# Input stage of a fused training kernel: group order 0, 1, 3, 2, the epsilons on other engines, small work spread over the first slots

### What is the reference?

```python
x = x + attn_a(layernorm(x), ...)      # the part below: 2048 tokens of width 128
x = x + ffn(layernorm(x), ...)         # 8 experts, top 2
x = x + attn_b(layernorm(x), ...)      # 16 heads, block-causal mask
x = x + ffn(layernorm(x), ...)

# attn_a
q, k, v = split(xn @ qkv_w + qkv_b)
q = q / (norm(q, per head of 8) + 1e-06) * qn_scale + qn_bias
k = k / (norm(k, per head of 8) + 1e-06) * kn_scale + kn_bias
theta = {gate, val: 128 x 512, proj: 512 x 128}
loss = mean((swish(k @ gate) * (k @ val) @ proj - v) ** 2)
for _ in range(2):                     # two training steps
    theta = theta - 0.1 * newton_schulz(grad(loss)(theta))
o = swish(q @ gate) * (q @ val) @ proj @ proj_w + proj_b
```

### What does the change do?

The groups go through the statistics in the order 0, 1, 3, 2. Statistics and their aggregation become two functions, so that VectorE can put other work between them; group 1 is now normalized by VectorE, group 3 by GpSimd (before: 1 by GpSimd, 2 by ScalarE, 3 by VectorE), and group 2 by VectorE. Loads are issued in another order. The layer norm's epsilon becomes the bias of ScalarE's square root; the 1e-6 of the lengths is added by ScalarE for group 0 and the query, by GpSimd for groups 1 to 3. The bias matmul of a projection is issued ahead of the wait for `xT`. The second transpose of group 0 is made twice, into two banks, and VectorE makes `kT` from one while ScalarE makes `kTh` from the other. Fewer keep-warm matmuls are issued. In the slots: `low_T` of groups 2 and 3 goes from slots 2 and 3 to 3 and 4, `projl` from slot 0 to 1, `kT` of group 1 from slot 1 to 0, the rows of group 0 from 1 to 2, value tile 1 goes to VectorE in slot 2, value tile 2 from slot 2 to 4, and `projT` is copied by VectorE in slot 0.

```diff
@@ loads
         load_x(0)
         load_x(1)
         sp.dma_start(self.w[:, :], k.a["qkv_w"]).then_inc(f["w"], 16)
+        load_x(3)
+        sp.dma_start(k.gv[:, 0:HID], k.a["ttt_gate"]).then_inc(f["gv"], 16)
         load_x(2)
-        load_x(3)
+        sp.dma_start(k.gv[:, HID:2 * HID], k.a["ttt_val"]).then_inc(f["gv2"], 16)
...
@@ on_pool, pool_in_slot
-        self.norm(pool, 1)
+        self.norm(pool, 3)
+        self.guard_beside(pool, 1)
...
+        self.guard_beside(pool, 2)
+        self.guard_beside(pool, 3)
...
-            pool.wait_ge(f["projh"], 1)
-            pool.tensor_tensor(flat(k.projl[:, :, :]), flat(k.proj[:, :, :]), flat(k.projh[:, :, :]).bitcast(F32), ALU.subtract).then_inc(f["projl"], 1)
-        elif s in (1, 2, 3):
-            self.low_T(pool, s)
+        elif s in (1, 3, 4):
+            self.low_T(pool, {1: 1, 3: 2, 4: 3}[s])
+            if s == 1:
+                pool.wait_ge(f["projh"], 1)
+                pool.tensor_tensor(flat(k.projl[:, :, :]), flat(k.proj[:, :, :]), flat(k.projh[:, :, :]).bitcast(F32), ALU.subtract).then_inc(f["projl"], 1)
@@ norm_root, guard, guard_beside
-        act.activation(k.rstd[:, self.rows(g)], k.guarded[:, self.rows(g)], ACT.Sqrt).then_inc(self.s["dev"], 1)
+        act.activation(k.rstd[:, self.rows(g)], k.moments[:, self.rows(g), 1], ACT.Sqrt, bias=self.eps[:, :]).then_inc(self.s["dev"], 1)
...
+    def guard(self, act, i):
+        act.wait_ge(self.s["len"], i + 1)
+        act.activation(self.ssq[:, i, :], self.ssq[:, i, :], ACT.Identity, bias=self.tiny[:, :]).then_inc(self.s["rt"], 1)
+
+    def guard_beside(self, pool, i):
+        pool.wait_ge(self.s["len"], i + 1)
+        pool.wait_ge(self.s["rt"], i)
+        pool.tensor_scalar(self.ssq[:, i, :], self.ssq[:, i, :], 1e-6, 0.0, ALU.add, ALU.add).then_inc(self.s["rt"], 1)
@@ on_scalar, from the first key copy on
         self.keep_xT(act, 0)
         self.norm_root(act, 1)
-        self.norm_root(act, 2)
+        self.high_weights(act, 0, "gv")
         self.square(act, 0)
-        act.wait_ge(f["gv"], 16)
-        act.activation(k.gvh[:, 0:HID], k.gv[:, 0:HID], ACT.Copy).then_inc(f["gvh"], 1)
-        self.norm_shifted(act, 2)
         self.norm_root(act, 3)
         self.keep_xT(act, 1)
+        self.norm_root(act, 2)
+        self.length(act, 0)
+        self.guard(act, 0)
+        self.square(act, 1)
         self.keep_xT(act, 2)
-        self.square(act, 1)
-        self.length(act, 0)
+        self.length(act, 1)
+        self.keep_xT(act, 3)
+        self.high_weights(act, 1, "gv2")
+        self.square(act, 2)
         act.wait_ge(f["pT"], 1)
-        for dst in (k.projT, k.pTh):
-            act.activation(dst[:, :], self.p_bank, ACT.Copy).then_inc(f["pTs"], 1)
-        self.keep_xT(act, 3)
-        self.square(act, 2)
-        act.wait_ge(f["gv2"], 16)
-        act.activation(k.gvh[:, HID:2 * HID], k.gv[:, HID:2 * HID], ACT.Copy).then_inc(f["gvh"], 1)
-        self.length(act, 1)
-        self.scaled(act, 0)
+        act.activation(k.pTh[:, :], self.p_bank, ACT.Copy).then_inc(f["pTs"], 1)
         self.square(act, 3)
         self.length(act, 2)
+        self.scaled(act, 0)
         self.length(act, 3)
@@ scalar_in_slot
         if s == 0:
             self.take_values(act, 0, "vTa")
+            self.scaled(act, 1)
+        elif s == 1:
             act.activation(flat(k.projh[:, :, :]), flat(k.proj[:, :, :]), ACT.Copy).then_inc(f["projh"], 1)
-            self.take_values(act, 1, "vTa")
-        elif s == 1:
+        elif s == 2:
             self.high_rows(act, 0)
-            self.scaled(act, 1)
-        elif s == 2:
             self.scaled(act, 2)
+        elif s == 3:
             self.high_rows(act, 1)
-        elif s == 3:
             self.scaled(act, 3)
@@ turn_unit
-        for n in range(RT):
-            last = pe.transpose(self.T[i][:, n * P:n * P + P], self.unit[i][:, n * P:n * P + P], self.k.ident[:, :])
+        for bank in [self.T[i]] + [self.K[0]] * (i == 0):
+            for n in range(RT):
+                last = pe.transpose(bank[:, n * P:n * P + P], self.unit[i][:, n * P:n * P + P], self.k.ident[:, :])
@@ on_tensor
-        idle(self.K[0], 15)
+        idle(self.K[0], 9)
         self.turn(pe, 0)
...
-        idle(self.K[3], 7)
+        idle(self.K[3], 3)
         self.turn(pe, 1)
+        self.project(pe, 1)
...
-        idle(self.K[3], 4)
-        self.turn(pe, 2)
-        self.project(pe, 1)
-        self.turn(pe, 3)
...
+        idle(self.K[3], 3)
+        self.turn(pe, 2)
+        idle(self.K[3], 2)
+        self.turn(pe, 3)
         self.project(pe, 2)
+        self.project(pe, 3)
         pe.wait_ge(f["spread"], 2)
         self.turn_unit(pe, 0)
-        self.project(pe, 3)
         self.values(pe, 0)
         pe.wait_ge(f["xTs"], self.GROUPS)
-        idle(self.X[0], 10)
+        idle(self.X[0], 4)
@@ first_T, first_low_T
-        dve.wait_ge(f["turned"], 1)
-        dve.wait_ge(f["kTh"], 1)
-        dve.tensor_scalar(self.kT[0], self.T[0], scale, shift, ALU.mult, ALU.add).then_inc(f["kT"], 1)
+        dve.wait_ge(self.s["turned"], 1)
+        dve.tensor_scalar(self.kT[0], self.K[0], scale, shift, ALU.mult, ALU.add).then_inc(self.s["kT"], 1)
@@ on_vector
-        for g in range(self.GROUPS):
-            dve.wait_ge(self.s_x[g], 16)
-            self.k.variances(dve, ln, self.rows(g), f["var"])
-            self.invert(dve, g, ln)
-            if g in (0, 3):
-                self.norm(dve, g)
+        self.stats(dve, 0)
+        self.aggregate(dve, 0)
+        self.invert(dve, 0)
+        self.norm(dve, 0)
+        self.stats(dve, 1)
+        self.aggregate(dve, 1)
+        self.stats(dve, 3)
+        self.invert(dve, 1)
+        self.norm(dve, 1)
+        self.aggregate(dve, 3)
+        self.stats(dve, 2)
+        self.invert(dve, 3)
+        self.aggregate(dve, 2)
         self.sum_squares(dve, 0)
-        self.divide(dve, 0, ln)
+        self.invert(dve, 2)
+        self.norm(dve, 2)
+        self.sum_squares(dve, 1)
+        self.divide(dve, 0)
...
-        self.sum_squares(dve, 1)
+        self.divide(dve, 1)
         self.sum_squares(dve, 2)
-        self.first_T(dve, ln)
         self.sum_squares(dve, 3)
-        self.divide(dve, 1, ln)
+        self.first_T(dve)
+        self.first_low_T(dve)
```

More of the change, by code:

```diff
@@ L647, in __init__ @@
         self.s_sw, self.s_error = s_sw, s_error
-        names = ("zero w bias vbias bias2 cols gv gv2 gvl proj projl pTl cst rep var dev root shift spread xT xTs kq sq ss rt unit turned kT kTh kTl "
+        names = ("zero w bias vbias bias2 cols gv gv2 gvl proj projl pTl cst eps rep stat var dev root spread xT xTs kq sq ss len rt inv unit turned kT kTh kTl "
                  "back kh kl vT vTa vTs pT pTs projh gvh").split()
@@ L652, in __init__ @@
         self.s_xn = [k.sem(f"f_xn{g}") for g in range(self.GROUPS)]
-        self.s_ln = k.sem("f_ln")
-        k.front_sems = k.sems[-(len(names) + 2 * self.GROUPS + 1):]
+        k.front_sems = k.sems[-(len(names) + 2 * self.GROUPS):]
         sb = lambda n, s, d=F32: c.enter_context(nc.sbuf_tensor("f_" + n, s, d))
@@ L661, in __init__ @@
         self.xT0 = sb("xT0", [P, SEQ])
-        self.shift = sb("shift", [P, NT])
+        self.eps, self.tiny = sb("eps", [P, 1]), sb("tiny", [P, 1])
         with ExitStack() as shared:
@@ L674 @@
     QUERY = NT // RT
+    STATS = (0, 1, 3, 2)
     UNITS = GROUPS + 1
@@ L702, in loads @@
         sp.dma_start(self.w[:, :], k.a["qkv_w"]).then_inc(f["w"], 16)
+        load_x(3)
+        sp.dma_start(k.gv[:, 0:HID], k.a["ttt_gate"]).then_inc(f["gv"], 16)
         load_x(2)
-        load_x(3)
+        sp.dma_start(k.gv[:, HID:2 * HID], k.a["ttt_val"]).then_inc(f["gv2"], 16)
         for n, name in enumerate(("qn_scale", "qn_bias", "kn_scale", "kn_bias")):
             sp.dma_start(self.narrow[:, n:n + 1], column(k.a[name])).then_inc(f["cols"], 16)
-        sp.dma_start(k.gv[:, 0:HID], k.a["ttt_gate"]).then_inc(f["gv"], 16)
-        sp.dma_start(k.gv[:, HID:2 * HID], k.a["ttt_val"]).then_inc(f["gv2"], 16)
         sp.dma_start(k.proj[:, :, :], k.a["ttt_proj"].rearrange("(c p) d -> p c d", p=P)).then_inc(f["proj"], 16)
@@ L715, in norm @@
         k, f = self.k, self.s
-        e.wait_ge(f["root"], g + 1)
+        e.wait_ge(f["root"], self.STATS.index(g) + 1)
         if g > 1:
@@ L735, in on_pool @@
         pool.memset(bias[:, :], 0.0).then_inc(f["zero"], 1)
+        pool.memset(self.eps[:, :], LN_EPS).then_inc(f["eps"], 1)
+        pool.memset(self.tiny[:, :], 1e-6).then_inc(f["eps"], 1)
         pool.memset(ones[:, :], 1.0).then_inc(f["cst"], 1)
@@ L749, in on_pool @@
         pool.wait_ge(f["bias2"], 1)
+        pool.wait_ge(self.s_xn[0], 1)
         pool.tensor_tensor(self.bias2[low_row, :], bias[low_row, :], self.bias2[low_row, :].bitcast(F32), ALU.subtract).then_inc(f["bias2"], 1)
         pool.wait_ge(f["bias2"], 2)
-        self.norm(pool, 1)
+        self.norm(pool, 3)
+        self.guard_beside(pool, 1)
         for n in range(2):
```

(146 more changed lines are left out.)

### Where does the old version spend its time?

One profiled execution on the slowest core, in us unless ns is written; L12 is line 12 of the kernel. 1 busy time (PEld: TensorE's weight loads), 2 busy tenths in 40 slices (PEclk: granted clock), 3 DMA queues, 4 the chain that ended last, 5 costly groups with the idle time before them and its releaser, 6 DMA issues. The chain is left out here.

```text
span 360.6 us, 6774 instructions; the slowest of 8 cores (360.0 to 360.6 us)
## 1 busy us (share of the span) xinstructions
PE 345.1 (96%) x2190; PEld 285.9 (79%) x2190; DVE 258.5 (72%) x638; ACT 225.8 (63%) x525; POOL 198.6 (55%) x206
## 2 busy tenths in 40 slices
PE   7998899999999989999999999999999979999997
PEld 7785678888888878678888888888798757777886
DVE  4788798777785854599867668665467867778745
ACT  2679775766684656677576568545751568787722
POOL 2423668778788326256877878924861414434410
DMA  6100000000000020000000000004500000000000
GB/s 173 56 0 1 2 0 0 3 1 3 0 2 0 0 68 1 2 0 0 3 1 2 1 0 2 0 3 134 161 0 2 1 2 0 3 2 2 2 2 15
DMA packets 6987, 5.83 MB, mean 16 GB/s; under 512 B 1060, under 2 KB 6438, under 8 KB 6824
## 3 DMA queue, kind: packets, MB, share of 16 engines
q1 hardware_dynamic: 6948, 5.39, 5.2%
q10 hardware_dynamic: 4, 0.00, 0.0%
HBM read 5.26 MB, written 0.13 MB: 15 GB/s over the span
## 5 line engine op out<-in xcount | busy, mean ns | idle before, releaser
L1159 POOL TENSOR_TENSOR g_dgl<-g_dg,g_dgh 128x512 fp32r<-128x512 f32 x28 | 36.2, 1292 | 21.7 <-ACT g_dgh L1227 21.7
L1159 POOL TENSOR_TENSOR g_dul<-g_du,g_duh 128x512 fp32r<-128x512 f32 x32 | 41.4, 1293 | 5.4 <-ACT g_duh L1221 5.4
L1159 POOL TENSOR_TENSOR g_hl<-work,g_hh 128x512 fp32r<-128x512 f32 x32 | 41.4, 1294 | 3.2 <-ACT g_hh L1240 3.2
L1207 ACT ACTIVATE work<-g_G 128x512 f32<-128x512 f32 x30 | 18.0, 600 | 36.6 <-PE g_G L67 36.5
L1491 DVE TENSOR_TENSOR g_hTl<-g_H,g_hTh 128x512 fp32r<-128x512 f32 x31 | 21.4, 690 | 17.7 <-ACT g_hTh L1234 17.6
L2112 POOL TENSOR_SCALAR t_pr<-t_pr,t_rinv 128x256 f32<-128x256 f32 (+1 forms) x32 | 18.3, 585 | 27.1 <-DVE t_rinv L2327 26.9
L1470 DVE SCALAR_TENSOR_TENSOR work<-work,g_G 128x512 f32<-128x512 f32 x30 | 20.5, 682 | 12.4 <-ACT work L1207 9.4
L1227 ACT ACTIVATE g_dgh<-g_dg 128x512 fp32r<-128x512 f32 x32 | 20.3, 634 | 10.0 <-DVE g_dg L1521 10.0
L2140 ACT ACTIVATE t_pr<-t_pr,t_nmin 128x256 f32<-128x256 f32 (+1 forms) x32 | 19.5, 611 | 9.2 <-DVE t_nmin L2319 9.2
L1521 DVE TENSOR_TENSOR g_dg<-g_B,g_w 128x512 f32<-128x512 f32 x32 | 21.8, 683 | 4.1 <-PE g_B L67 4.1
L1234 ACT ACTIVATE g_hTh<-g_H 128x512 fp32r<-128x512 f32 x31 | 18.8, 605 | 7.0 <-PE g_H L1343 7.0
(11 more groups left out here) (452 smaller groups left out, 1105.9 us busy)
## 6 DMA issues: line engine op xcount, KB each, us to landing
raw_wqkv<-in_w_qkv SPq DMA_DIRECT2D x1, 1536.0 KB, 8.2
x<-in_x SPq DMA_DIRECT2D x4, 256.0 KB, 5.1
raw_we<-in_We SPq DMA_DIRECT2D x1, 512.0 KB, 5.7
wout<-in_w_out SPq DMA_DIRECT2D x1, 512.0 KB
mask<-in_mask SPq DMA_DIRECT2D x1, 384.0 KB
gv<-in_ttt_gate SPq DMA_DIRECT2D x1, 256.0 KB, 6.3
gv<-in_ttt_val SPq DMA_DIRECT2D x1, 256.0 KB, 6.3
proj<-in_ttt_proj SPq DMA_DIRECT2D x1, 256.0 KB, 6.6
```

The costliest lines, as they stand in the source:

```text
L1159: pool.tensor_tensor(dst, src, high.bitcast(F32), ALU.subtract).then_inc(made, 1)
```

### How long did it take before?

| | |
|---|---|
| Time, median of 3 runs | 362.58 us (362.57 to 362.63) |
| The profiled execution: its own time, and its span on the slowest core | 362.33 us, 360.6 us |
| Spans of the 8 cores | 360.0 to 360.6 us |
| Busy over the span | PE 96%, VectorE (DVE) 72%, ScalarE (ACT) 63%, GpSimd (POOL) 55% |
| Busy from 12.0 to 24.5 us, out of 12.5 | PE 11.90, DVE 9.92, ACT 8.38, POOL 4.79 |
| Busy from 60 to 90 us, out of 30 | PE 30.00, DVE 22.80, ACT 18.65, POOL 23.36 |
| Granted TensorE clock | 1.00 in both stretches |

### What did the forecast say?

TensorE was taken as busy all the time from about 50 us, so gains ahead of slot 0 and in the first slots count whole: 362.6 - 3.2 - 0.9 = 358.5 us, range 356.8 to 360.4.

### Faster or slower?

Run time stayed within half a per cent, up by 0.48%.

The changed kernel takes 363.80 us, median of 7 runs (363.71 to 365.79), beside 362.62 us for the kernel before (7 runs, 362.50 to 362.71). The ratio of the mean times is 1.0048, with a 95% interval of 1.0029 to 1.0068; the medians alone give 1.0033, because two of the seven executions took over 365 us. The changed kernel is slower, by a third to a half of a per cent, where 4.1 us of gain were forecast. Medians and ratios in this document leave out two executions, of 380.96 and 403.42 us, in which the four cores of one die were 5 to 11% longer at a lower granted clock.

What follows compares the result with a forecast made beforehand.

Steps and rivals of the forecast that it cites:

- the four gains: Ahead of slot 0: earlier turn 1.4 us, kT/kTl work 0.8 - 0.5 + 0.6, shorter keep-warm tail 0.9; in the first slots 0.9.
- Near 18.1 us for the end of the last projection, so group 0 is turned 1.4 us earlier: Input stage: GpSimd normalizes group 3 until 15.4, projections end near 18.1, group 0's turn starts 1.4 us earlier than 19.51.
- kT beside kTh, the second bank and the shorter kTl, +0.9 us together: Group 0's chain before gate(0): parallel kT saves 0.8 us, second bank's transposes cost 0.5, kTl at 0.7 instead of 1.35 saves 0.6.
- The keep-warm tail ahead of gate(0), 0.9 us: TensorE between kTl and gate(0): fewer queued keep-warm matmuls, where 0.92 us stood before, save 0.9 us.
- The first slots, 0.9 us: Early slots: work moved off ScalarE, group 1 divided before slot 0, no VectorE wait for g_hl (0.98 in slot 4); 0.9 us gained.
- The strongest way to the other side: Slow group 3 normalization on GpSimd, last projection no earlier, slots 1 to 4 delayed 1 to 2 us: 363.5 us; slower chance 0.03.
- From about 50 us on what the input stage gives reaches the end whole: After about 50 us TensorE is always busy, so input-stage gains reach the end whole unless the pipeline's fill gives them back.

### Why was the prediction wrong?

The forecast was 358.5 us, 4.1 us faster: 3.2 us from an earlier gate(0), the first matmul of slot 0, and 0.9 us in the first slots. Measured were 363.80 us beside 362.62, a ratio of 1.0048. One cut that the forecast put at nothing made the kernel slower, and apart from it three of the four gains did not come either: with the first burst put back the change is worth 0.25%, 0.9 us.

**The main cause: the first keep-warm burst was cut from 30 to 18 matmuls.** This burst fills TensorE's time until there is real work. The prediction counted the shorter keep-warm tail ahead of gate(0) as a saving and put the cut of the first burst at nothing, without a reason: this step failed. The 18 end at 5.6 to 6.24 us, and TensorE starts on the first normalized tile only at 6.75 to 7.11 us. On three of eight cores TensorE went into this idle gap at half pace and stayed there until about 14 us, through full work: a projection's eight matmuls took 2.07 us instead of 1.16. gate(0) came at about 26.0 us there, against 23.04 to 23.56 us on the other five, and the kernel's time is that of its slowest core. Two runs on a second chip show that it is this number and no other part of the change: with the first burst alone put back to 30 matmuls the changed kernel ran at 0.9975 of the kernel before (0.9963 to 0.9986) and no core was late; and the kernel before with its burst alone cut to 18 ran at 1.0046 (1.0031 to 1.0061), with gate(0) at 26.4 us on two cores. Which cores are hit differs from execution to execution (5, 6 and 7 in one execution, 5 and 6 in the next), but in each of the seven executions at least one was (a span of 362.0 us or more), so the median pays it. Why one core is hit and another is not stays open: two of the five unhurt cores of the changed kernel had the same burst of 4.21 us, with gaps of 0.52 and 0.79 us behind it, and were at full pace from about 7.7 and 7.0 us on.

The Trainium skill, page "TensorE: Matmul & The Clock Gate", section "Part 1: The HAM clock gate", says that the number of matmuls at half rate at the start of a kernel varies from run to run of the same kernel. The traces fit this and show the same from core to core within one execution: the same burst of 30 took 6.41 us on core 2 and 5.78 us on core 4 of the kernel before.

**"Near 18.1 us for the end of the last projection, so group 0 is turned 1.4 us earlier": this step failed.** The prediction allowed 2.7 us, from 15.4 to 18.1, for one turn of group 3, one copy and two projections of 1.16 us with their bias matmuls. GpSimd's normalization of group 3 went as forecast (11.91 to 15.11 us on core 4, forecast 12.2 to 15.4), but what stands behind it took 3.86 us, to 18.97: 0.40 until the turn started, behind four keep-warm matmuls, 0.53 for the turn, and 2.93 for the two projections, 1.5 us each with the bias matmul. And the last projection now stands ahead of group 0's second transpose, where before it stood behind. The transposes started at 18.97 us on that core, before at 18.87: no gain. Group 0 had been divided at 15.85 us. With its transposes, its high part and its low part put ahead of group 3's last projection, square and sum, and 24 matmuls in the first burst, gate(0) came at 21.73 us on the mean of the cores, against 23.33 with 24 matmuls alone, and the kernel ran at 0.9943 of the kernel before (0.9927 to 0.9960), against 0.9983.

**kT beside kTh, the second bank and the shorter kTl, +0.9 us together: this held.** VectorE makes kT from a second transposed copy while ScalarE makes kTh, where before it waited for kTh. From the start of group 0's transposes to the end of its low part kTl it was 4.08 us before (18.87 to 22.95) and 3.04 after (18.97 to 22.01), both on core 4, so 1.0 us.

**The keep-warm tail ahead of gate(0), 0.9 us: this failed.** It has 8 matmuls instead of 20, but the value matmul ahead of it now waits for kT, to 21.26 us, and so the tail starts late. Between the end of kTl and gate(0) lie 1.03 us, before 0.92, both on core 4.

**The first slots, 0.9 us: wrong.** The waits of VectorE for GpSimd's low part `g_hl`, 1.11 and 1.01 us on core 4 of before, did go. In their place it waits for ScalarE's high part of the rows, `kh`, three times: 0.53, 0.87 and 1.40 us. The change moved the high part of the rows of groups 0 and 1 one slot later while their low part stayed in its slot, so that now both stand in the same slot; that this order makes the first two waits is read from the two traces and was not tried. The third is for group 2, whose high and low part stood in one slot before too, with a wait of 0.38 us; why it grew is open. On core 4 it is 31.20 us from gate(0) to the first matmul of slot 7, before 31.52, and 336.0 us from gate(0) to the end of the span, before 336.1 (359.0 - 23.04 and 360.0 - 23.87): 0.2 to 0.3 us of the 0.9.

**The strongest way to the other side named the wrong mechanism.** It had the slower time nearly right, 363.5 us, and that is luck: it took it from a last projection that ends no earlier, with group 3 on GpSimd, and from delays of 1 to 2 us in the slots. The last projection did end earlier (19.14 us on core 4, before 21.02), the slots took no longer, and the five cores at full pace are about 1 us faster than before.

**"From about 50 us on what the input stage gives reaches the end whole": this held**, in both directions: on cores 4 and 7 of the changed kernel gate(0) differs by 3.04 us and the span by 3.1.

### What carries over to other kernels?

A keep-warm burst at the start is no filler to be trimmed by count. Here 30 matmuls ran nearly until the first real work on every core and no core was late in the profiled executions; with 18 two or three of eight cores were, and the work behind went at half pace for another 7 us. When a change touches such a burst, compare the duration of one fixed matmul on every core, not busy shares, and look at all cores, since the time is the maximum over eight. A step that is moved earlier gains nothing while another chain's work still stands ahead of the next step on any engine: look at the order on each engine and move the whole chain, as was done here on three engines at once.

### What did the runs show of the hardware?

- Half pace can outlast real work. On core 7 of the changed kernel TensorE was busy 1.89, 2.00 and 2.00 us of the three 2 us windows from 7 to 13 us, and the matmuls went at full pace only from about 14 us on; a gap of 0.88 us stood ahead of these windows.
- Full pace behind a short gap is no promise. In one execution of the kernel before with the short burst, core 0 idled 1.31 us and stayed at full pace (six keep-warm matmuls in 0.83 us); core 7 idled 1.30 us, did its transposes and the same six matmuls at full pace, and then eight matmuls in 2.01 us instead of 1.16, at a granted clock of 0.59 from 9 to 11 us.
- The profile's granted clock can miss half pace at the start. It read 1.00 in the stretch in which 8 matmuls were done where another core did 17, and 0.59 in the one just named, in which a core fell back from full pace. The Trainium skill, page "TensorE: Matmul & The Clock Gate", section "Seeing it yourself", says that clock-gate events in a trace have been observed to be unreliable and are to be cross-checked; the trace agrees, with 2.07 against 1.16 us for the same eight matmuls at a granted clock of 1.00 on both cores.
